# Seven quarter products of a GNN layer: one W2 quarter split later, the last pair loaded elsewhere, and ScalarE's passes reordered

## What was changed

- `mix_places`: the plain quarter of `W2` (`odd[:, NH:D]`, "B22") was split third of five and now comes fourth, from the pair's odd buffer together with `odd[:, 0:NH]`; the sum T2 goes to a separate tile (`t2_sum`, in `row_bc`) and comes last.
- `mix_hi` and `mix_lo`: at stage `mt` the first part of pair `mt - 4` is two splits instead of three, and the second part of the pair before is three instead of two. The wait for the stored copies (`t_stored`) goes with the third split, so it moves from the first part to the second.
- The last pair is loaded into slot 9 and `s23_spare` instead of slots 9 and 10; the memset of its edge moves from `mt` = 9 to `mt` = 4, and the tiles of `s23` are assigned anew.
- In the product stages: the passes of sums 2 to 5 stand at `n` = 2, 4, 6, 8 (was 0, 2, 5, 8) on ScalarE; the norm of `h` comes ahead of sum 3; the squares of `Wpd` stand at `n` = 9 and 10 and those of `W` at `n` = 15 to 18 (was 6 to 12 for all).

```diff
-SQZ_AT = {6: range(0, 3), 7: range(3, 6), 8: range(6, 8), 9: range(8, 10), 10: range(10, 12), 11: range(12, 14),
-          12: range(14, 16)}
+SQZ_AT = {9: range(0, 4), 10: range(4, 8), 15: range(8, 10), 16: range(10, 12), 17: range(12, 14), 18: range(14, 16)}
-BUFFER_SLOTS = (1, 2, 5, 9, 10)
+BUFFER_SLOTS = (1, 2, 5, 9)
-SZ_AT = {0: 2, 2: 3, 5: 4, 8: 5}
+SZ_AT = {2: 2, 4: 3, 6: 4, 8: 5}
-Z_SUMS_AT = {5: 4, 7: 5}
+Z_SUMS_AT = {6: 4, 8: 5}
...
+        buffers.append(s23_spare[:, 0:2 * D].bitcast(F32))
...
-            n0, n1 = ((4 * NH, 5 * NH), (0, D), (D, 2 * D))[i - 2]
+            n0, n1 = ((0, D), (D, 2 * D), (4 * NH, 5 * NH))[i - 2]
-            return (odd[:, NH:D], even, odd)[i - 2], o[0][:, n0:n1], o[1][:, n0:n1]
+            return (even, odd, t2_sum)[i - 2], o[0][:, n0:n1], o[1][:, n0:n1]
...
-                if mt == BUFFER_SLOTS[-1] - 1:
-                    dve.wait_ge(S_["h_mm"], BUFFER_SLOTS[-1])
+                if mt == MIX_0:
                     V.memset(buffers[-1][P // 2:P, :], 0.0).then_inc(S_["w2_edge"], 1)
                 if mt - MIX_0 - 1 in range(KT):
-                    for i in range(3, 5):
+                    for i in range(2, 5):
                         mix_lo(mt - MIX_0 - 1, i)
...
-                    if i == 2 and k < KT - 1:
-                        act.wait_ge(S_["t_stored"], 32 * k)
-                    if i == 3:
+                    if i == 2:
                         act.wait_ge(S_["w2_mixed"], k + 1)
+                        if k < KT - 1:
+                            act.wait_ge(S_["t_stored"], 32 * k)
...
                 if mt - MIX_0 - 1 in range(KT):
-                    mix_hi(mt - MIX_0 - 1, 3, 5)
+                    mix_hi(mt - MIX_0 - 1, 2, 5)
                 if mt - MIX_0 in range(KT):
-                    mix_hi(mt - MIX_0, 0, 3)
+                    mix_hi(mt - MIX_0, 0, 2)
```

More of the change, by code:

```diff
@@ L171 @@
 SECOND = ("B11", "B21", "T4", "T2", "T3", "T1", "B22")
-STAGED = ("T1", "T3", "T4", "T2", "B22")
+STAGED = ("T1", "T3", "T4", "B22", "T2")
 S_ORDER = [(s, i) for i in range(KT) for s in (1, 3, 2)] + [(4, i) for i in range(KT)]
-Z_SUMS_AT = {5: 4, 7: 5}
+Z_SUMS_AT = {6: 4, 8: 5}
 S4_AT = {15 + 2 * i: i for i in range(KT)}
@@ L256, in build @@
         t_late = [arena3[:, at + 5 * NH * h:at + 5 * NH * (h + 1)] for h in range(2)]
-        s23 = [s23_spare] + [arena3[:, at + 4 * RH * k:at + 4 * RH * (k + 1)] for k in range(KT - 2)]
-        s23 += [arena3[:, (SLOTS - 2) * 2048:(SLOTS - 2) * 2048 + 4 * RH]]
+        s23 = [arena3[:, at + 4 * RH * k:at + 4 * RH * (k + 1)] for k in range(KT - 2)]
+        s23 = [s23[3], arena3[:, (SLOTS - 2) * 2048:(SLOTS - 2) * 2048 + 4 * RH], *s23[0:3], s23_spare]
         s23 = [v.rearrange("p (s h d) -> p s h d", s=2, h=2) for v in s23]
@@ L306, in build @@
         row_bc = sb("row_bc", [P, 1280], F32)
+        t2_sum = row_bc[:, 0:NH]
         s_temp = [row_bc[:, 0:RH], row_bc[:, RH:2 * RH]]
@@ L385, in build @@
         feat_in = [sem(f"feat_in{i}") for i in range(FBUFS)]
-        stage_in = [sem(f"stage_in{i}") for i in range(5)] + [S_["pairs_in"]] * len(BUFFER_SLOTS)
+        stage_in = [sem(f"stage_in{i}") for i in range(5)] + [S_["pairs_in"]] * (len(BUFFER_SLOTS) + 1)
         out_done = [sem(f"out_done{i}") for i in range(2)]
@@ L412, in build @@
             squares.append(squares[-1] + (kind == "sq"))
-            halves.append(halves[-1] + {"sq": 0, "split": 1, "mix": 1 if k % 2 else 4}[kind])
+            halves.append(halves[-1] + {"sq": 0, "split": 1, "mix": 2 if k % 2 else 3}[kind])
         first_mix = loads.index(("mix", "W2", 0, 0, D))
@@ L539, in load @@
                 elif b >= 5:
-                    sp.wait_ge(S_["h_mm"], BUFFER_SLOTS[b - 5])
+                    sp.wait_ge(S_["h_mm"], (*BUFFER_SLOTS, 1)[b - 5])
                     if k >= 4:
@@ L957, in mix @@
                 left, right = slice(0, NH), slice(NH, D)
-                for i in range(3):
+                for i in range(2):
                     mix_lo(k, i)
-                dve.wait_ge(S_["stage_lo"], mixed(k, 2))
+                dve.wait_ge(S_["stage_lo"], mixed(k, 1))
                 link(V.tensor_tensor(even[:, left], even[:, right], even[:, left], ALU.subtract))
                 link(V.tensor_tensor(even[:, right], odd[:, right], even[:, right], ALU.subtract))
-                link(V.tensor_tensor(odd[:, right], odd[:, right], even[:, left], ALU.subtract))
-                V.tensor_tensor(odd[:, left], odd[:, right], odd[:, left], ALU.subtract).then_inc(S_["w2_mixed"], 1)
+                link(V.tensor_tensor(t2_sum, odd[:, right], even[:, left], ALU.subtract))
+                V.tensor_tensor(odd[:, left], t2_sum, odd[:, left], ALU.subtract).then_inc(S_["w2_mixed"], 1)
             def mix_lo(k, i):
@@ L977, in sums_of @@
                     dve.wait_ge(S_["h_edge"], 2)
+                    dve.wait_ge(S_["stage_lo"], mixed(KT - 1, 4))
                 elif k == KT - 1:
@@ L1074, in _ @@
                     sums_of(S_AT[mt])
-            sums_of(SZ_AT[0])
             sums_of(SZ_AT[2])
@@ L1105, in z_lo @@
                 ins.then_inc(S_["z_lo"], 1)
+            sums_of(SZ_AT[4])
             for n in range(RT, NZ):
@@ L1372, in s_hi @@
                 act.wait_ge(S_["s_sum"], s_at(s, k))
-                if k == 1:
+                if k == 2:
                     act.wait_ge(S_["t_stored"], 32 * KT)
@@ L1581, in _ @@
                         .then_inc(S_["z_hi"], 1)
+                if n == RT - 1:
+                    norm(4, H_, H_ + 1)
+                    act.wait_ge(S_["z_coef"], 1)
                 if n in SZ_AT:
@@ L1584, in _ @@
                         s_hi(s, SZ_AT[n])
-                if n == RT - 1:
-                    norm(4, H_, H_ + 1)
-                    act.wait_ge(S_["z_coef"], 1)
                 if n in S4_AT:
@@ L1591, in _ @@
                     square(sw[k])
-                if n == 14:
+                if n == 19:
                     act.wait_ge(S_["stage_sq"], squares[-1])
```

## The program it belongs to

```python
h = relu(gcn_conv(layernorm(x), W1, b1))      # 1250 x 1500
out = gcn_conv(h, W2, b2)                     # h @ W2 (1500 x 1024), then the sum over edges
x = x + out
x = x + ffn(layernorm(x))                     # W, Wp and the low-rank experts
```

## Baseline

| What | Value |
| --- | --- |
| Time, median of 3 runs | 791.34 us (791.34 to 791.87) |
| The profiled execution's own time | 793.34 us |
| Its span | 791.5 us |
| TensorE busy (matmuls) | 711.1 us, 90% of the span |
| VectorE / ScalarE / GpSimd busy | 431.1 / 331.3 / 124.1 us |
| Line 1908 (the `h` stages): busy, idle before | 160.8, 9.9 us (9.0 of it ended by ScalarE line 1533) |
| Line 1945 (the quarter products): busy, idle before | 142.3, 13.6 us (8.4 of it ended by ScalarE line 1568) |
| TensorE's gaps ahead of 475.10, 480.55 and 486.01 us | 2.00, 1.39, 1.41 us |
| One pass of sums on VectorE (line 983 at 408.46, again at 416.71) | 8.25 us |
| A store of split quarters to DRAM, issue to landing (median) | 6.2 us |
| Chain that ended last | TensorE 46%, VectorE 20%, DMA 14%, ScalarE 12% |

### Its profile

The page is one execution under the profiler, slowest core; times in us unless marked ns, Lnnn a source line. Parts: engine busy times, 40 slices in busy tenths (PEclk is TensorE's granted clock), DMA queues, the critical chain, the costliest instruction groups (busy, mean ns, idle before and its releaser), DMA issues.

```text
span 791.5 us, 11119 instructions
## 1 busy us (share of the span) xinstructions
PE 711.1 (90%) x4092; PEld 387.5 (49%) x4092; DVE 431.1 (54%) x873; ACT 331.3 (42%) x643; POOL 124.1 (16%) x162
## 2 busy tenths in 40 slices
PE   4577789999799999978888998999999999999996
PEld 3465665555355555434433443444445577444443
DVE  7477552325541043455589643956867658943122
ACT  5466661664567565555543454321144244100000
POOL 1259850000000000000000000002900010300000
PEclk9798779999899999988899999999999999999998
DMA  4400002353444313332212365204311031011111
GB/s 147 180 4 4 4 7 80 92 150 108 132 139 131 116 73 120 120 120 94 100 66 81 110 204 194 80 26 166 114 58 55 1 117 54 0 54 54 54 53 48
DMA packets 24079, 69.50 MB, mean 88 GB/s; under 512 B 4503, under 2 KB 7319, under 8 KB 24016
## 3 DMA queue, kind: packets, MB, share of 16 engines
q1 hardware_dynamic: 18256, 46.40, 18.2%
q0 software_dynamic: 5760, 22.22, 7.6%
HBM read 55.38 MB, written 12.98 MB: 86 GB/s over the span
## 4 chain that ended last, share of the span: by engine, by line
PE 46%; DVE 20%; DMA 14%; ACT 12%; issue 5%; POOL 2%; SPq 0%; ACTq 0%; DVEq 0%; POOLq 0%
PE psum L2035 11%; PE psum L1908 8%; PE psum L1973 8%; PE psum L1945 7%; DMA stage<-in_W 5%; DMA w_sums_dram<-arena 4%; PE psum L1784 4%; DVE arena L951 3%; PE psum L1744 2%; DMA stage<-in_WT 2%; DVE arena L970 2%; PE psum L1705 2%; ACT junk L1330 2%; ACT arena L1352 2%; DVE arena L1206 2%
## 5 line engine op out<-in xcount | busy, mean ns | idle before, releaser
L1908 PE MATMUL psum<-arena 128*128 128x417 f16 (+1 forms) x864 | 160.8, 349 | 9.9 <-ACT val L1533 9.0
L1945 PE MATMUL psum<-arena 128*128 128x512 f16 x630 | 142.3, 389 | 13.6 <-ACT arena L1568 8.4
L1908 PEld LDWEIGHTS psum<-arena 128*128 128x128 f16 x864 | 85.9, 100 | 84.1 <-ACT val L1533 10.2
L1945 PEld LDWEIGHTS psum<-arena 128*128 128x128 f16 x630 | 62.4, 100 | 92.7 <-ACT arena L1568 10.3
L2035 PE MATMUL psum<-arena 128*128 128x512 f16 (+1 forms) x480 | 106.5, 382 | 0.6 <-DVE arena L1223 0.6
L1705 PE MATMUL psum<-adj,arena 128*128 128x417 f16 (+3 forms) x480 | 91.4, 351 | 5.3 <-DVE val L1021 4.6
L1973 PE MATMUL psum<-arena,adj 128*128 128x512 f16 (+3 forms) x400 | 87.8, 379 | 0.0
L2035 PEld LDWEIGHTS psum<-arena 128*128 128x128 f16 (+1 forms) x480 | 48.5, 101 | 57.1 <-issue 2.2
L1705 PEld LDWEIGHTS psum<-adj,arena 128*128 128x128 f16 (+1 forms) x480 | 47.6, 100 | 46.3 <-issue 6.0
L1286 DVE SCALAR_TENSOR_TENSOR arena<-psum,small,arena 128x512 f32<-128x512 f32 (+1 forms) x40 | 27.6, 745 | 63.7 <-PE psum L2035 46.1
L1973 PEld LDWEIGHTS psum<-arena,adj 128*128 128x128 f16 (+3 forms) x400 | 40.1, 100 | 44.6
(11 more groups left out here) (284 smaller groups left out, 856.8 us busy)
## 6 DMA issues: line engine op xcount, KB each, us to landing
stage<-in_W SPq DMA_DIRECT2D x32, 384.0 KB, 3.2
arena<-in_x SPq DMA_DIRECT2D x18, 512.0 KB, 6.5
stage<-in_W SPq DMA_DIRECT2D x17, 512.0 KB, 3.4
w_sums_dram<-arena POOLq DMA_DIRECT2D x12, 640.0 KB, 6.2
arena<-w_sums_dram POOLq DMA_DIRECT2D x10, 768.0 KB, 6.6
stage<-in_WT SPq DMA_DIRECT2D x12, 512.0 KB, 3.6
out<-arena POOLq DMA_DIRECT2D x9, 512.0 KB, 2.9
arena<-in_W SPq DMA_DIRECT2D x5, 512.0 KB
```

Source lines behind the costliest of these rows:

```text
L1908: ins = T.matmul(bank[3 * (mt % 2) + j][0:m, 0:n], w1_slot[mt][:, wp, k, 0:m], t1T[tp][:, k, n0:n0 + n], start=(k == 0 and q == 0), stop=( ...
L1945: ins = T.matmul(bank[BANKS[g][r]], first_factor(g, hp, k, r), t_buf[g % 2][:, k, wp, :], start=(k == 0 and q == 0 and not onto), stop=(k ...
```

## Measured

Run time went down by 3.0%.

The changed kernel took 768.9 us (median of 4 runs, 766.65 to 770.22) where the kernel before took 791.61 us beside it. The ratio is 0.9698 with a 95% interval of 0.9659 to 0.9738: about 3% faster. The profiled execution took 770.22 us, its span is 768.4 us, and TensorE was busy for 700.0 us of it (711.1 before).

The account below looks back on a forecast made before the run. The prediction held that TensorE should be the bound but was held up by ScalarE; gains of 11.3 + 7.6 + 5, about 24 us, gave 767 us, 8 times in 10 between 759 and 777.

Parts of the forecast that it names:

- Four gaps of TensorE disappear, 11.3 us: h stages: idle gaps of 3.66, 2.33, 3.00 and 2.34 us, evictions queued behind ScalarE's store wait, go; 11.3 us gained.
- The slow clock behind three of them disappears, 7.6 us: Three h stages after gaps: 15.54, 14.66, 14.66 us for 72 matmuls against 12.4 us at full clock; 7.6 us gained.
- The store, 6.2 us, has a whole stage of 12.4 us to land: h stages: third split and wait go behind the next eviction, giving the 6.2 us store a 12.4 us stage.
- The wait of the eviction of h stage 10 for the store of pair 4 stays: Quarter products: store of pair 4 still holds this eviction; most of the 2.85 and 3.57 us gaps kept, perhaps later.
- The product stages gain 5 us together beyond the first gap: Quarter products: less gain expected than in the h stages, counted as 5 us from these stages together.
- The squares of W leave the critical place: Last three product gaps, 4.8 us, came from squares awaiting loads; squares of W leave there, those of Wpd come in.
- slower case: ScalarE, later at squares, delays last sums and z conversions; product waits exceed h-stage gains, about 796 us; slower chance 0.03.
- Nothing behind the products changes: After the quarter products: no change in time expected.
- The sum: Whole kernel: 11.3 + 7.6 + 5, about 24 us gained.

## Afterwards

### Why the prediction was right

The main cause: ScalarE runs its program in order, and the wait for the store of the pair before stood ahead of the next eviction, so TensorE ran out of free PSUM banks. With that one wait put back into the changed kernel the time was 790.81 us, 0.9962 of the kernel before timed beside it. With the later split (and its wait) alone put into the kernel before it was 771.67 us, 0.9747. The other two parts matter little: with the last pair back in its old buffers the time was 769.48 us (0.9694), and with the old order in the product stages 773.69 us (0.9757), against 768.9 us (0.9698) for the whole change.

Point by point, 767 us being predicted and 768.9 measured:

- **Four gaps of TensorE disappear, 11.3 us, as the eviction no longer queues behind the wait for a store.** The size was right: the gaps of 3.66, 2.33, 3.00 and 2.34 us at the end of the h stages are all gone. The reason holds for the first three. Ahead of the fourth, the kernel before shows ScalarE waiting 5.47 us for the load of the last pair, and then 1.85 us in the eviction itself for a store that still had to leave the buffer it writes. It came to that round late, 5.74 us of the round before having gone to the last of the waits for a store. With the later split alone, waits of 4.76 and 2.26 us stood at the same two places, but the eviction began about 8 us ahead of the end of the h stages instead of 2.1, and there was no gap. Nor does every wait cost: the first one for a store, 8.41 us, left no gap, as ScalarE still had slack (its eviction at 296.42 us had waited 4.33 us for TensorE). In ScalarE's timeline before:

```profile
313.79 0.72 ACT L1367 ACTIVATE arena<-arena,small 128x512 f16<-128x512 f32 x1 [8.41 <-DMA w_sums_dram<-arena]
...
382.78 1.95 ACT L1367 ACTIVATE arena<-arena,small 128x512 f16<-128x512 f32 x3 [5.47 <-DMA arena<-in_W]
386.58 0.70 ACT L1533 ACTIVATE val<-psum,cols,small 128x417 f32<-128x417 f32 x1 [1.85 <-DMA w_sums_dram<-arena]
```

- **The slow clock behind three of them disappears, 7.6 us.** The mechanism was right and the size too large: it was 6.4 us. The three disturbed stages had 44.86 us busy for 216 matmuls, at a mean granted clock of 0.88; after, 504 matmuls took 89.80 us at 1.00, which is 38.5 us for 216. The prediction took 12.4 us for an undisturbed stage from a 10 us stretch in which the trace lists 58 matmuls, but such a stretch also counts those that it cuts at its edges. A whole piece, 288 matmuls in 51.44 us, is 56 in 10 us and would have given 12.86 us for a stage. On the two levels of the clock (1.2 and 2.4 GHz) the Trainium skill says in "TensorE: Matmul & The Clock Gate", section "What's actually happening", that it is activity that releases the lower one. The trace before agrees: behind the gap of 3.66 us TensorE was busy throughout, at a granted clock of 0.50 from 338.50 to 342.00 us, 0.71 from there to 345 us and 1.00 from 345 to 354 us.
- **The store, 6.2 us, has a whole stage of 12.4 us to land.** It was enough, but by less than thought. The 6.2 us are the median of one transfer; a pair's store is two, and from its issue to ScalarE going on took 10.0, 8.2 and 11.2 us in the changed kernel (318.69 to 328.69, 333.31 to 341.53 and 346.15 to 357.31 us). ScalarE still waited for them, 1.78, 1.79 and 3.68 us, but now with slack, so none of these h stages waited.
- **The wait of the eviction of h stage 10 for the store of pair 4 stays, and with it most of the two gaps at the start of the products (2.85 and 3.57 us).** Right: ScalarE stood 5.61 us there, and one gap of 4.47 us stayed of the 6.42. With the last pair in its old buffers that wait was 2.36 us and the gap 2.48 us.
- **The product stages gain 5 us together beyond the first gap.** Measured 4.5 us, by another split than thought. Gaps of 11.2 us became 9.2, which is 2.1 us less. The other 2.4 us came from the clock: the same 635 records of matmuls were busy 139.94 us instead of 142.35, at a mean granted clock of 0.98 instead of 0.97. The prediction had not counted the clock there, so that the sum of these stages came so close is in part luck.
- **The squares of W leave the critical place.** They did, but they made a new wait that the prediction named only for its slower case, in which ScalarE is late with the last sums: with the squares at stages 15 to 18, ScalarE waited up to 5.43 us for their loads. VectorE waited 8.64 us behind it for a rounded sum, and TensorE 3.88 us for the PSUM bank that VectorE had not read. That is nearly what was saved there (4.8 us before, 0.81 + 3.88 us after).
- **Nothing behind the products changes.** Right, 246.9 us in both.
- **The sum.** By the two traces 11.3 + 6.4 + 4.5 us is 22.2 us of the 23.1 by which the spans differ. Nearly all of the rest, 0.8 us, lies ahead of the h stages from `mt` = 5 on; the prediction had nothing there, and its cause stays open.

The chain of that new wait, in the changed kernel's own timelines, first ScalarE:

```profile
467.95 1.06 ACT L1331 ACTIVATE junk<-stage 128x1024 bf16<-128x1024 f32 x1 [5.43 <-DMA stage<-in_WT]
...
472.58 1.06 ACT L1331 ACTIVATE junk<-stage 128x1024 bf16<-128x1024 f32 x1 [2.25 <-DMA stage<-in_WT]
473.55 0.19 ACT L1331 ACTIVATION_READ_ACCUMULATOR junk<-stage 128x1 f32 x1
473.64 0.72 ACT L1380 ACTIVATE arena<-row_bc 128x640 f16<-128x640 f32 x1
```

then VectorE:

```profile
474.39 0.82 DVE L1009 TENSOR_TENSOR arena<-row_bc,arena 128x640 f16<-128x640 f32 x1 [8.64 <-ACT arena L1380]
475.53 0.75 DVE L1103 SCALAR_TENSOR_TENSOR arena<-val,small,arena 128x512 f16<-128x512 f32 x1 [0.31 <-ACT arena L1581]
476.20 0.68 DVE L1119 TENSOR_TENSOR arena<-psum,arena 128x512 f32<-128x512 f32 x1
```

The read of the bank (VectorE line 1119) ends at 476.88 us, and TensorE goes on at 476.94. This chain is read from the trace and from the program's order; no run took the squares away.

### What to carry to other kernels

On an engine that runs in order, look at what stands behind each wait, not only at what it guards: waits of 5.74 to 7.67 us for a store left TensorE a gap in each of three h stages, and the same waits, one eviction later, left it none there. Work that only needs its buffer free is best put behind the work that another engine is waiting for. A long wait moved off one critical place should be followed to the next: the squares that no longer held up the copies held up the sums instead.

### What was not expected of the hardware

- An earlier load was worth nothing, and it slowed a store. With the last pair loaded early, both pieces of the load (512 and 368 KB) were issued from 345.93 us on and the store of pair 3 at 346.15 us, and ScalarE could go on only at 357.31 us (11.2 us). With the pair in its old buffers the first piece was issued with the store as well (346.26 and 346.48 us) but the second only at 355.18 us: that store held ScalarE up no more at 353.87 us (7.4 us at most), and the gap at the fourth product stage was 2.48 instead of 4.47 us. The other traces say the same: 10.9 us with both pieces beside the store (359.88 to 370.81 us with the wait put back, 345.01 to 355.94 us with the old order), 6.9 us with the first alone in the kernel before (361.42 to 368.32 us). Store and load were issued by GpSimd and SyncE. The Trainium skill says in "DMA: Bandwidth & Descriptors", section "Issuing engines are not separate DMA queues", that DMAs of all engines end up on the same 16 DMA engines and interleave; these traces agree.
- A gap does not always lower the clock: behind the 2.82 us gap of the changed kernel with the wait put back the stage took 12.99 us, at a granted clock of 1.00 throughout, and behind a gap of 2.33 us in the kernel before a stage took 14.66 us, with the clock at 0.50 from 358 to 360 us.
